# TensorE's share of a weighted row sum: from diagonal matmuls to rows scaled by ScalarE and added by accumulating transposes, 25 rows a tile instead of 21

## The chip, the cores and the metric

The kernel runs on one core of one Trainium2 chip. The metric is the device time of one execution in microseconds (us); lower is better. A core has five engines that run their own instruction streams and meet only in semaphores: TensorE (PE in the rows; PEld is its weight load), VectorE (DVE), ScalarE (ACT), GpSimd (POOL) and SyncE (SP, which only issues loads and stores here).

## What is computed

One layer on 4096 tokens of width 512, all in float32: a Mamba-2 block with a residual and a layer norm, then a block that looks up experts (PEER) with a residual and a second layer norm. The change touches only the last sum of the second block. Cut to what matters, the reference says:

```
h = silu(x @ W_up.T + b_up) @ W_down.T + b_down          # 4096 x 256
sx, sy, ix, iy = top 8 of each half key, 8 heads
sc, indices = top 8 of the 64 pair sums, 8 heads          # 64 experts a token
de, ue = down_embed[indices], up_embed[indices]           # rows of 256 and of 512
z = silu(einsum('btd,bthkd->bthk', h, de) * softmax(sc))  # 64 weights a token
out = einsum('bthk,bthkd->btd', z, ue)                    # 64 weighted rows a token
x = layernorm(x + out)
```

## The kernel before

The tokens are cut into 32 tiles of 128, one token on each partition. `tile(i, first, ahead)` stands once in every engine's program and is unrolled. In it the engines do three things at once: the expert rows of tile i-1 (`old(...)`), the up and down projection, the keys and the top-8 search of tile i, and the whole Mamba block of tile i+1. At the end of it the first rows of tile i are begun (`new(...)`). There is no scheduler: the order in which the engines take these pieces is the order of the calls in each `tile`.

**The rows.** A token has 64 picks, so a tile has 64 gathers (`gathers`, L279), each an indirect DMA issued by GpSimd that brings one row of 768 numbers (256 of `down_embed`, 512 of `up_embed`) to each partition. They land in a ring of 13 slots, and the gather of row k waits until row k-13 was used. `GROUPS` cuts the 64 rows into 22 groups (0 to 21) and gives each row a letter. VectorE makes the dot product of every row with `h` (`dot`, L1152). ScalarE turns a group's dot products into weights (`coefs`, L657: silu of the product with the softmax). Then the row's 512 numbers are added with that weight:

- a D row by VectorE, in `weigh` (L1166), two groups after its dot (`LAG`), in a running sum that lies in a PSUM bank;
- a P row by TensorE, in `weighted` (L508): ScalarE makes a 128x128 diagonal matrix of the 128 tokens' weights (L666, four buffers, `DIAGS`), and TensorE multiplies it with the row, 128x512, accumulating in PSUM bank 5 (`SUM`).

Of the 64 rows 21 are P and 43 are D. At the end `back_sum` (L1197) adds the two sums on VectorE, and `back_norm` norms and stores the tile. A P row's slot in the ring is given back by TensorE, once for each group that has P rows (`row_pe`, `signal_of`).

**What stands around it.** TensorE's order in a tile is: `xbc_proj` (L342) and `turn_xbc` (L355) of tile i+1; `turn_x1` (L452); the P rows of groups 4 to 6; `up_proj` in four parts (L465) and `turn_up` (L472) with groups 7 and 8 between; `down_proj` (L481) with groups 9 and 10 between; `turn_h` (L489), groups 11 and 12, `key_scores` (L496), `z_proj` (L362), group 13, the Mamba scan (L371 to L428) with groups 14 to 19 between, `turn_y` (L434), groups 20 and 21, `out_proj` (L444) and the first four groups of the next rows. ScalarE serves all of these: among others `xbc_copy` (L679) copies the projection out of PSUM, `inputs` (L688, L691) does so after the transposes, `turn_x1` (L779) copies `x1T` for the up projection, `skip_term` (L703) writes the eight 128x128 blocks of `xskip`, `end_decay` (L744) scales `xdec`, `state_decay` (L752) the state, and `history` (L671) moves three columns of `raw`. VectorE ends the Mamba scan of tile i+1 with `scan_out` (L1023), `scan_add` (L1030) and `scan_gate` (L1036), after group 21's dots; TensorE's `turn_y` waits for it. VectorE's `private` (L1070) adds the bias to `h` when the down projection is done; `masked_products` (L1014) is its longest single instruction.

The first lines of the old form, in `weighted` and in `coefs`:

```python
m = pe.matmul(bank[SUM][:, :], diag_c[:, (len(PE_ROWS) * t + n) % DIAGS, :], ring[:, k % RING, DP:ROW],
              start=(n == 0), stop=(n == len(PE_ROWS) - 1))
```

```python
act.activation(diag_c[:, ...], ident, ACT.Copy, scale=coef[:, k:k + 1]).then_inc(diag_ok, 1)
```

Of the kernel before, what the change touches and what calls it, by code (L numbers as in the profile page):

```python
# [25 lines left out]
P = 128  # L26
# [31 lines left out]
DIAGS = 4  # L58
GROUPS = ("DD", "PPPD", "DD", "DDD", "PPD", "DDD", "DD", "DDD", "PDDD", "DDD", "DDD", "DDDD", "PDD", "PPPD", "PP", "PDD", "PPPP", "D", "DDD", "PPPD", "D", "PDD")
# [7 lines left out]
PE_GRPS = [g for g in range(NGRP) if "P" in GROUPS[g]]  # L67
NPG = len(PE_GRPS)
assert FIRST[NGRP] == PICKS and FIRST[NEW] < RING


def signal_of(k):
    return PE_GRPS.index(max(g for g in PE_GRPS if FIRST[g] <= k)) + 1
# [6 lines left out]
def build(nc, uT, u, W_in, W_out, W_upT, W_downT, W_q, keysT, embed, consts, iota8, conv_w, conv_b,  # L80
          dt_bias, A_log, D_cols, norm_cols, b_up, b_down, out):
    with ExitStack() as ctx:
# [3 lines left out]
        def sem(name):  # L86
# [10 lines left out]
        xskip = sb("xskip", [P, KX, P])  # L97
# [44 lines left out]
        diag_c = sb("diag_c", [P, DIAGS, P])  # L142
# [8 lines left out]
        btok, cbm = bcb[:, 0, :], bcb[:, 1, :]  # L151
        y = xdt
# [13 lines left out]
        X1T, UP_BANKS, DOWN, HT, SIM_BANKS, SUM = 6, (4, 1, 7, 2), 6, 6, (7, 6), 5  # L166
# [14 lines left out]
                    1: [acc[:, 0, 0:3 * P], acc[:, 1, 0:3 * P], diag_c[:, 0:3, :].rearrange("p a b -> p (a b)")]}  # L181
# [16 lines left out]
        yT_mm, op_mm, x1T_mm, h1_mm, hp_mm, hT_mm, sim_mm, row_pe = (  # L198
            sem(n) for n in ("yT_mm", "op_mm", "x1T_mm", "h1_mm", "hp_mm", "hT_mm", "sim_mm", "row_pe"))
# [63 lines left out]
        def _(pool):  # L263
# [5 lines left out]
            def gathers(t, half, first):  # L269
                pool.wait_ge(idx_ok, t + 1)  # L270
                for k in range(PICKS):

                    j, of = (k - RING, t) if k >= RING else (max(range(k, PICKS, RING)), t - 1)
                    if k >= RING or not first:
                        if j in PE_ROWS:
                            pool.wait_ge(row_pe, NPG * of + signal_of(j))
                        else:
                            pool.wait_ge(row_used, len(DVE_ROWS) * of + DVE_ROWS.index(j) + 1)
                    pool.indirect_dma_start(  # L279
                        out=ring[:, k % RING, :], out_offset=None, in_=embed,  # L280
                        in_offset=bass.IndirectOffsetOnAxis(ap=idx[:, half, k:k + 1], axis=0))\
                        .then_inc(row_in[k % RING], 16)
# [8 lines left out]
        def _(pe):  # L291
# [220 lines left out]

            def tile(i, first, ahead):
# [60 lines left out]
                if ahead:  # L574
                    out_proj(i + 1, False, 0)
                new(0)
# [33 lines left out]
            for g in range(NEW, NGRP):  # L610
                weighted(NT - 1, g, False)

        @block.scalar
        def _(act):
# [36 lines left out]
            def coefs(t, g):  # L651
# [10 lines left out]
                for k in mine:  # L662
                    n = PE_ROWS.index(k)
# [4 lines left out]
            def history(i):  # L668

                act.wait_ge(conv_ok, PARTS * 3 * i)  # L670
                act.activation(raw[:, :, 0:TAPS - 1], raw[:, :, P:P + TAPS - 1], ACT.Copy).then_inc(hist_ok, 1)  # L671
                act.wait_ge(hist_ok, i)
                act.wait_ge(y_mm, i)

            def xbc_copy(i, part):

                act.wait_ge(xr_mm, 3 * i + part + 1)
# [143 lines left out]
            def tile(i, first, ahead):  # L821
# [10 lines left out]
                if ahead:  # L832
                    history(i + 1)
# [51 lines left out]
                if ahead:  # L885
                    state_decay(i + 1, range(NH // 2))
                    state_decay(i + 1, range(NH // 2, NH))
                    turn_y(i + 1)
                new(0, 1)
# [478 lines left out]
```

## Time and profile before

| | |
|---|---|
| time, median of 3 runs | 3187.76 us (3183.36 to 3192.43) |
| span of the profiled execution | 3168.2 us |
| what lies around the span, against the median | 19.6 us |
| busy share of the span | PE 89%, PEld 47%, DVE 88%, ACT 66%, POOL 66% |
| granted TensorE clock, mean over the span | 0.956 of full speed |
| chain that ended last, by engine | PE 57%, POOL 11%, DVE 10%, DMA 10%, ACT 6%, issue 6% |
| instructions | 39919 |

The page gives no separate total for the profiled execution: its own time is its span, first to last instruction, and the 19.6 us beside it is the median less the span. A busy share is an average over a tile whose parts have different limits, so the stretches of one tile are read apart. The times in the rows are us from the span's start unless ns stands beside them.

### The profile page before, as it was taken

The numbers are of one execution on the slowest core, as the hardware profiler recorded it, in microseconds if no ns is written. First come the engines' busy times: TensorE is split into PE (matmuls) and PEld (weight loads), VectorE is DVE, ScalarE is ACT, GpSimd is POOL, SyncE is SP. The second block draws the span as 40 slices with busy tenths as digits, with TensorE's granted clock in tenths as the row PEclk, the third lists the DMA queues.
The fourth block names the chain that finished last, engine by engine and source line by source line (L and its number), as shares of the span: only waits on it lengthen the run. The fifth ranks groups of instructions, "written<-read, shape, count | busy, mean of one in ns | idle before, by whom it ended". The sixth has DMA issues, their size and how long they took to land.

```text
span 3168.2 us, 39919 instructions
## 1 busy us (share of the span) xinstructions
PE 2818.4 (89%) x9216; PEld 1501.1 (47%) x9216; DVE 2783.2 (88%) x10160; ACT 2105.8 (66%) x6641; POOL 2098.0 (66%) x2056
## 2 busy tenths in 40 slices
PE   7998999999899999999999999899899999998963
PEld 4444455545454545444445444444445454444431
DVE  3488999999989899999999899898999999898987
ACT  4476766767776667776666677666676666677642
POOL 0067666677667677666667767667766666766676
PEclk9999999999999999999999999999999999999986
DMA  8078888888888788888888888888888888888888
GB/s 289 16 265 277 276 270 269 274 283 289 275 270 267 261 282 293 279 281 269 269 275 300 263 277 280 265 268 291 270 278 275 271 275 290 282 279 275 269 296 280
DMA packets 189837, 856.45 MB, mean 270 GB/s; under 512 B 36192, under 2 KB 39392, under 8 KB 189088
## 3 DMA queue, kind: packets, MB, share of 16 engines
q0 software_dynamic: 163840, 805.44, 76.5%
q1 hardware_dynamic: 19104, 34.87, 3.2%
q10 hardware_dynamic: 6656, 13.60, 1.2%
q8 instruction: 73, 1.20, 0.1%
q14 instruction: 164, 1.34, 0.1%
HBM read 845.38 MB, written 8.39 MB: 269 GB/s over the span
## 4 chain that ended last, share of the span: by engine, by line
PE 57%; POOL 11%; DVE 10%; DMA 10%; ACT 6%; issue 6%; SPq 0%; DVEq 0%; ACTq 0%; POOLq 0%
PE bank L465 14%; POOL ring L279 11%; DMA ring<-embed,idx 10%; PE bank L508 8%; PE bank L362 7%; PE bank L481 6%; PE bank L342 5%; DVE bank L1166 4%; PE bank L496 4%; PE bank L444 3%; PE bank L371 3%; ACT xc L691 3%; DVE ring L1152 2%; PE bank L472 2%; ACT raw L688 1%
## 5 line engine op out<-in xcount | busy, mean ns | idle before, releaser
L279 POOL DMA_INDIRECT ring<-embed,idx x2048 | 2096.7, 1024 | 1057.9 <-issue 544.3
L1166 DVE SCALAR_TENSOR_TENSOR bank<-ring,coef,bank 128x512 f32<-128x512 f32 x1312 | 990.8, 755 | 7.4 <-issue 0.2
L1152 DVE SCALAR_TENSOR_TENSOR ring<-ring,hcur 128x256 f32<-128x256 f32 x2048 | 827.1, 423 | 185.7 <-DMA ring<-embed,idx 182.6
L508 PE MATMUL bank<-ring,diag_c 128*128 128x512 f32 x1344 | 668.8, 628 | 119.6 <-ACT diag_c L666 103.9
L657 ACT ACTIVATE coef<-prob,zp 128x1 f32<-128x1 f32 x2048 | 459.1, 293 | 456.1 <-DVE ring L1152 454.9
L465 PE MATMUL bank<-w_up,zs 128*128 128x512 f32 x1024 | 490.4, 630 | 69.2 <-ACT zs L779 65.8
L508 PEld LDWEIGHTS bank<-ring,diag_c 128*128 128x128 f32 x1344 | 246.6, 199 | 385.8 <-issue 224.9
L465 PEld LDWEIGHTS bank<-w_up,zs 128*128 128x128 f32 x1024 | 200.7, 201 | 329.7 <-issue 238.6
L997 DVE SCALAR_TENSOR_TENSOR xc<-raw,taps,xc 128x128 f32<-128x128 f32 x960 | 266.0, 351 | 53.8 <-ACT xc L691 53.8
L342 PE MATMUL bank<-w_in,ut 128*128 128x512 f32 (+1 forms) x768 | 285.1, 524 | 4.4 <-ACT seg L679 4.3
L666 ACT ACTIVATE diag_c<-cst,coef 128x128 f32<-128x128 f32 x672 | 234.8, 394 | 49.4 <-PE bank L508 38.9
L444 PE MATMUL bank<-w_out,xdec 128*128 128x512 f32 x512 | 241.5, 627 | 1.4 <-ACT xdec L761 1.3
L786 ACT ACTIVATE h<-bank 128x512 f32<-128x512 f32 x128 | 76.2, 595 | 234.4 <-PE bank L465 234.4
L481 PE MATMUL bank<-w_down,seg 128*128 128x256 f32 x1024 | 231.6, 379 | 0.0
L362 PE MATMUL bank<-w_in,ut 128*128 128x512 f32 x512 | 226.7, 596 | 4.4 <-ACT xc L691 4.4
L342 PEld LDWEIGHTS bank<-w_in,ut 128*128 128x128 f32 x768 | 144.2, 190 | 152.4 <-issue 125.3
L481 PEld LDWEIGHTS bank<-w_down,seg 128*128 128x128 f32 x1024 | 189.6, 190 | 23.1
L1152 DVE DVE_READ_ACCUMULATOR ring<-ring,hcur 128x1 f32 x2048 | 175.2, 86 | 0.0
L444 PEld LDWEIGHTS bank<-w_out,xdec 128*128 128x128 f32 x512 | 105.6, 208 | 146.3 <-issue 125.8
L362 PEld LDWEIGHTS bank<-w_in,ut 128*128 128x128 f32 x512 | 97.8, 191 | 127.6 <-issue 127.6
L712 ACT ACTIVATE seg<-cst,cur 128x128 f32<-128x128 f32 x512 | 155.6, 390 | 0.0
L792 ACT ACTIVATE seg<-bank,bup 128x128 f32<-128x128 f32 x512 | 145.8, 373 | 14.1 <-PE bank L472 14.1
(147 smaller groups left out, 3685.1 us busy)
## 6 DMA issues: line engine op xcount, KB each, us to landing
ring<-embed,idx POOLq DMA_INDIRECT x2048, 4.6
ring<-uT SPq DMA_DIRECT2D x4, 2048.0 KB, 14.3
ut<-uT SPq DMA_DIRECT2D x32, 256.0 KB, 6.5
zs<-u SPq DMA_DIRECT2D x32, 256.0 KB, 5.7
out<-acc SPq DMA_DIRECT2D x32, 256.0 KB, 4.7
w_up<-W_upT ACTq DMA_DIRECT2D x1, 4096.0 KB, 12.7
w_in<-W_in ACTq DMA_DIRECT2D x1, 2560.0 KB, 17.0
w_in<-W_in ACTq DMA_DIRECT2D x1, 2048.0 KB, 21.5
```

Source lines behind the costliest of these rows:

```text
L279: pool.indirect_dma_start(out=ring[:, k % RING, :], out_offset=None, in_=embed, in_offset=bass.IndirectOffsetOnAxis(ap=idx[:, half, k:k + ...
L342: m = pe.matmul(bank[XR_BANKS[part]][:, 0:hi - lo], uT_v[:, k, :], w_in[:, k, DI + lo:DI + hi], start=(k == 0), stop=(k == KD - 1))
L362: m = pe.matmul(bank[Z_BANKS[b]][:, :], uT_v[:, k, :], w_in[:, k, b * BANK:(b + 1) * BANK], start=(k == 0), stop=(k == KD - 1))
L444: m = pe.matmul(bank[OP][:, :], yT[:, c * P:(c + 1) * P], w_out[:, c, :], start=(c == 0), stop=(c == KX - 1))
L465: m = pe.matmul(bank[UP_BANKS[b]][:, :], x1T[:, k, :], w_up[:, k, b * BANK:(b + 1) * BANK], start=(k == 0), stop=(k == KD - 1))
L481: m = pe.matmul(bank[DOWN][:, 0:DP], h1T[:, c, :], w_down[:, c, :], start=(c == 0), stop=(c == KU - 1))
L508: m = pe.matmul(bank[SUM][:, :], diag_c[:, (len(PE_ROWS) * t + n) % DIAGS, :], ring[:, k % RING, DP:ROW], start=(n == 0), stop=(n == len(P ...
L657: m = act.activation(coef[:, k:k + 1], prob_v[:, k:k + 1], ACT.Silu, scale=zp[:, k:k + 1])
L666: act.activation(diag_c[:, (len(PE_ROWS) * t + n) % DIAGS, :], ident, ACT.Copy, scale=coef[:, k:k + 1]).then_inc(diag_ok, 1)
L997: m = dve.scalar_tensor_tensor(out=xc[:, c, :], in0=raw[:, c, j:j + P], scalar=taps[:, c, j:j + 1], in1=xc[:, c, :], op0=ALU.mult, op1=ALU ...
L1152: m = dve.scalar_tensor_tensor(out=ring[:, k % RING, 0:DP], in0=ring[:, k % RING, 0:DP], scalar=1.0, in1=hcur[:, :], op0=ALU.mult, op1=ALU ...
L1166: dve.scalar_tensor_tensor(out=total if n == len(DVE_ROWS) - 1 else running[:, :], in0=ring[:, k % RING, DP:ROW], scalar=coef[:, k:k + 1], ...
```

## The change

P rows are done in another way. ScalarE scales the row itself by the 128 weights into one of four buffers of 128x512 (`scaled`, `BUFS`), in place of the 128x128 diagonal. TensorE adds it to bank 5 by four accumulating 128x128 transposes. Bank 5 then holds the sum transposed, so it is turned back once a tile: ScalarE copies it to `turned` (`sum_out`), TensorE transposes it into bank 2 (`turn_back`, `BACK`), and `back_sum` adds that. Signals are given row by row: a P row's ring slot is given back by ScalarE's scaling (`scaled_ok`), and a buffer by TensorE's fourth transpose (`row_pe`). Groups 6, 7, 9 and 18 have one P row more and one D row fewer: 25 P and 39 D.

To make room, `xskip` no longer has a tile of its own but lies in `raw`; `history` moves from the beginning of the tile to the end of `conv_silu`, and the waits that stood with it go to `xbc_copy` and `inputs`. `turn_xbc` gets a wait for `back_sum` because of bank 2.

```diff
-GROUPS = ("DD", "PPPD", "DD", "DDD", "PPD", "DDD", "DD", "DDD", "PDDD", "DDD", "DDD", "DDDD", "PDD", "PPPD", "PP", "PDD", "PPPP", "D", "DDD", "PPPD", "D", "PDD")
+GROUPS = ("DD", "PPPD", "DD", "DDD", "PPD", "DDD", "PD", "PDD", "PDDD", "PDD", "DDD", "DDDD", "PDD", "PPPD", "PP", "PDD", "PPPP", "D", "PDD", "PPPD", "D", "PDD")
...
# gathers (GpSimd)
-                            pool.wait_ge(row_pe, NPG * of + signal_of(j))
+                            pool.wait_ge(scaled_ok, NPR * of + PE_ROWS.index(j) + 1)
...
# turn_xbc (TensorE)
+                    if XBC_BANKS[part] == BACK and i > 2:
+                        pe.wait_ge(sum_ok, 3 * i - 8)
...
# weighted (TensorE)
-                    pe.wait_ge(diag_ok, len(PE_ROWS) * t + n + 1)
+                    pe.wait_ge(scaled_ok, NPR * t + n + 1)
                     if n == 0 and not first:
-                        pe.wait_ge(sum_ok, 3 * t - 2)
-                    m = pe.matmul(bank[SUM][:, :], diag_c[:, (len(PE_ROWS) * t + n) % DIAGS, :], ring[:, k % RING, DP:ROW],
-                                  start=(n == 0), stop=(n == len(PE_ROWS) - 1))
-                if rows_of(g, "P"):
+                        pe.wait_ge(turned_ok, t)
+                    for c in range(KD):
+                        m = pe.matmul(bank[SUM][:, c * P:(c + 1) * P], scaled[:, (NPR * t + n) % BUFS, c * P:(c + 1) * P],
+                                      ident, start=(n == 0 and c == 0), stop=(n == NPR - 1 and c == KD - 1),
+                                      is_transpose=True, skip_group_check=True)
                     m.then_inc(row_pe, 1)
+            def turn_back(t):
+                pe.wait_ge(turned_ok, t + 1)
+                for c in range(KD):
+                    m = pe.transpose(bank[BACK][:, c * P:(c + 1) * P], turned[:, c * P:(c + 1) * P], ident)
+                m.then_inc(back_mm, 1)
...
# coefs (ScalarE)
-                    if len(PE_ROWS) * t + n >= DIAGS:
-                        act.wait_ge(row_pe, NPG * (t - (n < DIAGS)) + signal_of(PE_ROWS[n - DIAGS]))
-                    act.activation(diag_c[:, (len(PE_ROWS) * t + n) % DIAGS, :], ident, ACT.Copy, scale=coef[:, k:k + 1]).then_inc(diag_ok, 1)
+                    if n >= BUFS:
+                        act.wait_ge(row_pe, n - BUFS + 1)
+                    act.activation(scaled[:, n % BUFS, :], ring[:, k % RING, DP:ROW], ACT.Copy, scale=coef[:, k:k + 1])\
+                        .then_inc(scaled_ok, 1)
+            def sum_out(t):
+                act.wait_ge(row_pe, NPR * (t + 1))
+                if t > 0:
+                    act.wait_ge(back_mm, t)
+                act.activation(turned[:, :], bank[SUM][:, :], ACT.Copy).then_inc(turned_ok, 1)
...
# back_sum (VectorE)
-                dve.wait_ge(row_pe, NPG * (t + 1))
-                dve.tensor_tensor(total, total, bank[SUM][:, :], ALU.add).then_inc(sum_ok, 1)
+                dve.wait_ge(back_mm, t + 1)
+                dve.tensor_tensor(total, total, bank[BACK][:, :], ALU.add).then_inc(sum_ok, 1)
```

Two places show how the instructions stand. TensorE from the end of the Mamba scan to the up projection: `turn_y`, the P row of group 21, `out_proj`, the three rows of group 1, `xbc_proj` and `turn_xbc`, `turn_x1`, the rows of groups 4 to 6, `up_proj`. Before:

```order
L434 MATMUL bank<-cst,xdt 128x128 x8
L508 MATMUL bank<-ring,diag_c 128x512
L444 MATMUL bank<-w_out,xdec 128x512 x8
L508 MATMUL bank<-ring,diag_c 128x512 x3
L342 MATMUL bank<-w_in,ut 128x512 x8
L342 MATMUL bank<-w_in,ut 128x256 x4
L355 MATMUL bank<-cst,seg 128x128 x10
L452 MATMUL bank<-cst,xdt 128x128 x4
L508 MATMUL bank<-ring,diag_c 128x512 x2
L465 MATMUL bank<-w_up,zs 128x512 x8
```

and with the change:

```order
L432 MATMUL bank<-cst,xdt 128x128 x8
L506 MATMUL bank<-cst,scaled 128x128 x4
L442 MATMUL bank<-w_out,xdec 128x512 x4
L514 MATMUL bank<-cst,turned 128x128 x4
L442 MATMUL bank<-w_out,xdec 128x512 x4
L506 MATMUL bank<-cst,scaled 128x128 x12
L338 MATMUL bank<-w_in,ut 128x512 x8
L338 MATMUL bank<-w_in,ut 128x256 x4
L353 MATMUL bank<-cst,seg 128x128 x10
L450 MATMUL bank<-cst,xdt 128x128 x4
L506 MATMUL bank<-cst,scaled 128x128 x12
L463 MATMUL bank<-w_up,zs 128x512 x8
```

The turning back stands between the halves of `out_proj`, and ahead of the up projection there are now three P rows (twelve transposes) instead of two: the third is group 6's.

ScalarE from group 5's weights to the first copy out of the up projection: `inputs`, `turn_x1` (which writes `x1T`, a part of `zs`), group 6's weights, the last `inputs`, `save_x1`, group 7's weights. Before:

```order
L657 ACTIVATE coef<-prob,zp 128x1 x3
L688 ACTIVATE raw<-bank 128x4x128
L691 ACTIVATE xc<-bank,cbias,taps 128x128 x4
L779 ACTIVATE zs<-bank 128x512
L657 ACTIVATE coef<-prob,zp 128x1 x2
L688 ACTIVATE raw<-bank 128x2x128
L691 ACTIVATE xc<-bank,cbias,taps 128x128 x2
L819 ACTIVATE x<-xdt 128x512
L657 ACTIVATE coef<-prob,zp 128x1 x3
L786 ACTIVATE h<-bank 128x512
```

and with the change:

```order
L664 ACTIVATE coef<-prob,zp 128x1 x3
L701 ACTIVATE raw<-bank 128x4x128
L704 ACTIVATE xc<-bank,cbias,taps 128x128 x4
L793 ACTIVATE zs<-bank 128x512
L664 ACTIVATE coef<-prob,zp 128x1 x2
L673 ACTIVATE scaled<-ring,coef 128x512
L701 ACTIVATE raw<-bank 128x2x128
L704 ACTIVATE xc<-bank,cbias,taps 128x128 x2
L833 ACTIVATE x<-xdt 128x512
L664 ACTIVATE coef<-prob,zp 128x1 x3
L673 ACTIVATE scaled<-ring,coef 128x512
L800 ACTIVATE h<-bank 128x512
```

Group 6's row is scaled (L673) behind `turn_x1`'s copy (L793) and its own two weights; group 7's behind `save_x1`.

## Rows read from the trace of the kernel before

**Rows 1.** Line 434, 240 to 2960 us: count, ns min/median/max, first and last start.

```profile
L434 PE MATMUL bank<-cst,xdt x232: 272/421/477, 263.1 to 2901.8; 128*128 128x128 f32 x116
```

**Rows 2.** Chain that ended last, 2391 to 2488: start us, us, what.

```profile
2390.99 0.43 DVE h L1070
...
2391.91 0.86 PE bank L508 x2
...
2417.07 2.88 POOL ring L279
...
2420.24 4.77 DMA ring<-embed,idx
...
2429.41 1.20 DVE xdt L1023 x2
...
2435.04 1.71 PE bank L508 x2
2436.74 7.70 PE bank L444 x16
...
2447.02 8.59 PE bank L342 x24
...
2469.88 0.44 PE bank L472 x4
...
2486.31 0.44 DVE h L1070
```

**Rows 3.** VectorE's instructions in time, 2411 to 2454 (idle before, releaser in brackets).

```profile
2416.83 2.29 DVE L1014 TENSOR_TENSOR seg<-seg,bcb 128x2048 f32<-128x2048 f32 x1
...
2422.84 0.42 DVE L1152 SCALAR_TENSOR_TENSOR ring<-ring,hcur 128x256 f32<-128x256 f32 x1 [0.98 <-DMA ring<-embed,idx]
...
2425.04 0.43 DVE L1152 SCALAR_TENSOR_TENSOR ring<-ring,hcur 128x256 f32<-128x256 f32 x1 [1.77 <-DMA ring<-embed,idx]
...
2425.39 2.33 DVE L1166 SCALAR_TENSOR_TENSOR bank<-ring,coef,bank 128x512 f32<-128x512 f32 x3
```

**Rows 4.** GpSimd's instructions in time, 2391 to 2440.

```profile
2405.92 0.94 POOL L279 DMA_INDIRECT ring<-embed,idx  x1 [3.85 <-PE bank L508]
```

**Rows 5.** ScalarE's instructions in time, 2391 to 2488.

```profile
2392.23 3.60 ACT L712 ACTIVATE seg<-cst,cur 128x128 f32<-128x128 f32 x12
...
2405.68 0.40 ACT L666 ACTIVATE diag_c<-cst,coef 128x128 f32<-128x128 f32 x1 [1.18 <-PE bank L508]
...
2416.45 1.28 ACT L666 ACTIVATE diag_c<-cst,coef 128x128 f32<-128x128 f32 x4
...
2425.08 2.00 ACT L744 ACTIVATE xdec<-xdt,decay 128x64 f32<-128x64 f32 x8
...
2451.28 0.67 ACT L657 ACTIVATE coef<-prob,zp 128x1 f32<-128x1 f32 x3 [1.32 <-DVE ring L1152]
...
2452.58 0.57 ACT L679 ACTIVATE seg<-bank 128x512 f32<-128x512 f32 x1
...
2460.83 0.53 ACT L657 ACTIVATE coef<-prob,zp 128x1 f32<-128x1 f32 x2
...
2462.16 0.70 ACT L819 ACTIVATE x<-xdt 128x512 f32<-128x512 f32 x1
2462.68 0.72 ACT L657 ACTIVATE coef<-prob,zp 128x1 f32<-128x1 f32 x3
```

**Rows 6.** TensorE's instructions in time, 2391 to 2488.

```profile
2433.07 1.97 PE L434 MATMUL bank<-cst,xdt 128*128 128x128 f32 x8 [3.87 <-DVE xdt L1036]
...
2461.05 8.83 PE L465 MATMUL bank<-w_up,zs 128*128 128x512 f32 x16 [2.19 <-ACT zs L779]
```

**Rows 7.** Chain over the whole run: the last up projection of 7.13 us.

```profile
2835.42 7.13 PE bank L465 x16
```

**Rows 8.** Windows: us, PE, PEld, DVE, ACT, POOL busy (instructions), PEclk, DMA share, GB/s.

```profile
2461.00:2465.00 4.00, 3.95 (x6) 1.67 (x7) 4.00 (x17) 2.40 (x9) 2.95 (x4) 0.65 0.81 223
...
2367.00:2371.00 4.00, 3.57 (x9) 1.66 (x10) 4.00 (x14) 2.78 (x10) 2.99 (x4) 1.00 0.79 218
```

More of the change, by code:

```diff
@@ L57 @@
 BANK = 512
-DIAGS = 4
-GROUPS = ("DD", "PPPD", "DD", "DDD", "PPD", "DDD", "DD", "DDD", "PDDD", "DDD", "DDD", "DDDD", "PDD", "PPPD", "PP", "PDD", "PPPP", "D", "DDD", "PPPD", "D", "PDD")
+BUFS = 4
+GROUPS = ("DD", "PPPD", "DD", "DDD", "PPD", "DDD", "PD", "PDD", "PDDD", "PDD", "DDD", "DDDD", "PDD", "PPPD", "PP", "PDD", "PPPP", "D", "PDD", "PPPD", "D", "PDD")
 NEW = 4
@@ L66 @@
 DVE_ROWS = [k for k in range(PICKS) if KINDS[k] == "D"]
-PE_GRPS = [g for g in range(NGRP) if "P" in GROUPS[g]]
-NPG = len(PE_GRPS)
+NPR = len(PE_ROWS)
 assert FIRST[NGRP] == PICKS and FIRST[NEW] < RING
-def signal_of(k):
-    return PE_GRPS.index(max(g for g in PE_GRPS if FIRST[g] <= k)) + 1
 def rows_of(g, kind):
@@ L96, in build @@
         ident, later, upto, ones = (cst[:, n, :] for n in range(4))
-        xskip = sb("xskip", [P, KX, P])
         iota = sb("iota", [P, TOP])
@@ L141, in build @@
         coef = sb("coef", [P, PICKS])
-        diag_c = sb("diag_c", [P, DIAGS, P])
+        scaled = sb("scaled", [P, BUFS, D])
+        turned = sb("turned", [P, D])
         st6b = sb("st6b", [P, 6])
@@ L151, in build @@
         btok, cbm = bcb[:, 0, :], bcb[:, 1, :]
+        xskip = raw[:, 0:KX, TAPS - 1:]
         y = xdt
@@ L165, in build @@
         Y_BANKS, ST_BANKS, YT_BANKS, OP, XBC_BANKS = (6, 7), (4, 1), (2, 0), 6, (7, 2, 0)
-        X1T, UP_BANKS, DOWN, HT, SIM_BANKS, SUM = 6, (4, 1, 7, 2), 6, 6, (7, 6), 5
+        X1T, UP_BANKS, DOWN, HT, SIM_BANKS, SUM, BACK = 6, (4, 1, 7, 2), 6, 6, (7, 6), 5, 2
         running = bank[3]
@@ L180, in build @@
         soft_buf = {0: [acc[:, 0, n * P:(n + 1) * P] for n in range(3)],
-                    1: [acc[:, 0, 0:3 * P], acc[:, 1, 0:3 * P], diag_c[:, 0:3, :].rearrange("p a b -> p (a b)")]}
+                    1: [acc[:, 0, 0:3 * P], acc[:, 1, 0:3 * P], scaled[:, 0, 0:3 * P]]}
         soft_tiles = {0: slice(0, DTB), 1: slice(DTB, NT)}
@@ L197, in build @@
             sem(n) for n in ("xbc_mm", "z_mm", "seg_mm", "xT_mm", "cb_mm", "yoff_mm", "y_mm", "st_mm"))
-        yT_mm, op_mm, x1T_mm, h1_mm, hp_mm, hT_mm, sim_mm, row_pe = (
-            sem(n) for n in ("yT_mm", "op_mm", "x1T_mm", "h1_mm", "hp_mm", "hT_mm", "sim_mm", "row_pe"))
+        yT_mm, op_mm, x1T_mm, h1_mm, hp_mm, hT_mm, sim_mm, row_pe, back_mm = (
+            sem(n) for n in ("yT_mm", "op_mm", "x1T_mm", "h1_mm", "hp_mm", "hT_mm", "sim_mm", "row_pe", "back_mm"))
         hist_ok, raw_ok, tap_ok, xc_ok, z_ok, am_ok, e_ok, dec_ok = (
@@ L575, in tile @@
                     out_proj(i + 1, False, 0)
+                if not first:
+                    turn_back(i - 1)
                 new(0)
@@ L611, in _ @@
                 weighted(NT - 1, g, False)
+            turn_back(NT - 1)
         @block.scalar
@@ L662, in coefs @@
                 for k in mine:
-                    n = PE_ROWS.index(k)
-                    if len(PE_ROWS) * t + n >= DIAGS:
-                        act.wait_ge(row_pe, NPG * (t - (n < DIAGS)) + signal_of(PE_ROWS[n - DIAGS]))
-                    act.activation(diag_c[:, (len(PE_ROWS) * t + n) % DIAGS, :], ident, ACT.Copy, scale=coef[:, k:k + 1]).then_inc(diag_ok, 1)
[L668 to L673, printed above, removed]
+                    n = NPR * t + PE_ROWS.index(k)
+                    if n >= BUFS:
[7 more added lines that the diff above has]
+                act.activation(turned[:, :], bank[SUM][:, :], ACT.Copy).then_inc(turned_ok, 1)
             def xbc_copy(i, part):
+                if part == 0 and i > 0:
+                    act.wait_ge(y_mm, i)
                 act.wait_ge(xr_mm, 3 * i + part + 1)
@@ L686, in inputs @@
                 at = bank[XBC_BANKS[b]]
+                if b == 0 and i > 0:
+                    act.wait_ge(hist_ok, i)
+                    act.wait_ge(y_mm, i)
                 act.wait_ge(xbc_mm, 3 * i + b + 1)
@@ L697, in conv_silu @@
                 act.activation(xc[:, :, :], xc[:, :, :], ACT.Silu).then_inc(xc_ok, 1)
+                act.activation(raw[:, :, 0:TAPS - 1], raw[:, :, P:P + TAPS - 1], ACT.Copy).then_inc(hist_ok, 1)
             def skip_term(i):
@@ L830, in new @@
                         coefs(i, g)
-                if ahead:
-                    history(i + 1)
                 old(4)
@@ L888, in tile @@
                     turn_y(i + 1)
+                if not first:
+                    sum_out(i - 1)
                 new(0, 1)
@@ L927, in _ @@
                 coefs(NT - 1, g)
+            sum_out(NT - 1)
             back_sqrt(NT - 1)
```

4 lines of the change are left out of this document (2 added, 2 removed).

## The prediction

> **What bounds the kernel now.** I read the table of busy shares first: TensorE 89%, VectorE 88%, neither full, so the end is set by hand-overs between them and not by one engine's sum. Then the chain that ended last, laid along one tile from one `private` to the next: 2390.99 to 2486.31, 95.3 us [rows 2]. The mean over 28 tiles is (2901.8 - 263.1) / 28 = 94.2 us [rows 1], so this tile stands for the rest. The chain falls into two stretches:
>
> - **Search stretch**, `private` at 2390.99 to `turn_y` at 2433.07, 42.1 us [rows 2, 6]. VectorE is what ends it: it has no gaps but two waits for gathered rows, 0.98 and 1.77 us [rows 3], and TensorE waits 3.87 us for it at the end [rows 6].
> - **Projection stretch**, 2433.07 to 2486.31, 53.2 us. TensorE runs through, but for 2.19 us before the up projection, where it waits for ScalarE's `x1T` [rows 6].
>
> A microsecond counts only if it is taken from or put on these two: TensorE's work in the first stretch and VectorE's in the second are cover.
>
> **The change part by part.**
>
> *Prices.* A P row costs TensorE 0.86 us now [rows 2]; four 128x128 transposes cost 0.44 (L472 [rows 2]). ScalarE's diagonals cost 0.31 us in a run (1.28 for four), like the 128-wide scalings of L712 (3.60 / 12 = 0.30) [rows 5]. No row scales 512 numbers by a weight per partition. The nearest is a plain 512-wide copy in SBUF, L819: 0.70 us alone, the next instruction 0.52 after its start [rows 5]. So a scaled row takes 0.52 to 0.70 in a run; I take 0.60, because the weight per partition pushes it up and overlap pulls it down, and 0.70 for one that somebody waits for. Per tile TensorE goes from 21 x 0.86 = 18.1 to 25 x 0.44 + 0.44 = 11.4 us, VectorE loses four additions of 2.33 / 3 = 0.78 us [rows 3], and ScalarE gains 25 x 0.60 + 0.52 - 21 x 0.31 = 9.0 us. The question is where these lie.
>
> *Search stretch: ring slots come free earlier.* GpSimd waits 3.85 us for group 13's rows [rows 4], which TensorE does only behind `z_proj`. ScalarE's scaling now frees them at once, so GpSimd is ahead until it needs group 16's slots for rows 61 to 63. Group 16's scaling comes earlier by the 1.18 us that a diagonal waits for a buffer [rows 5] (buffers now come free row by row) and by 0.42 for group 12's shorter row ahead of `key_scores`, later by three rows between at +0.29: 0.7 us earlier, so its first row is ready at 2416.45 - 0.7 + 0.70 = 2416.4. Gather 61 is then issued beside VectorE's L1014, where gather 59 took 2.88 us instead of 0.94 [rows 2, 3, 4]; 62 and 63 follow at 1.2 us each (0.94, and 0.29 between two: 2419.95 to 2420.24 [rows 2]), row 63 at 2421.5, landing 4.77 later [rows 2] at 2426.3. VectorE's scan could start at 2426.7.
>
> ScalarE has a say as well: `scan_out` needs the second half of `xdec`. Group 16's four rows end at 2418.2, then group 17's weight, the first `xdec` half (2.00 [rows 5]) and group 18's weights and row lead to 2421.7; group 19's dots end at 2422.1 (L1014's end, seven dots at 0.34 and an addition; a dot takes 0.42 and overlaps), its four weights take 0.85 (three take 0.67 [rows 5]), its three rows 1.9, the second half 2.00: 2426.9. So the scan starts at 2426.9 instead of 2429.41 [rows 2]: **-2.5 us**. Its floor is VectorE without the two waits and without one row of group 18: 2.75 + 0.78 = -3.5. The other end, with 0.70 a row (eight rows, 0.8): -1.7.
>
> *Projection stretch, up to `turn_xbc`.* TensorE saves 1.26 us on group 1's three rows and 0.85 on group 21's, and pays 0.44 for turning back. But the third part of `xbc_proj` needs ScalarE's copy of the first, which ended at 2453.15 [rows 5]; TensorE came for it at 2447.02 + 16 x 0.43 = 2453.9 [rows 2], so only 0.7 of this can be had. That copy now stands behind five scaled rows (+0.29 each, 1.45) and `sum_out` (0.52); against these stand ScalarE's wait of 1.32 us for VectorE's dots [rows 5] and dots that come earlier. Between -0.7 and +1.0; I take **0**.
>
> *Group 6's new row is a wait.* TensorE now does it between `turn_x1` and `up_proj`, and ScalarE makes it behind `x1T`, for which TensorE waits already. Group 6's weights end at 2461.36 [rows 5], the scaling takes 0.70 more and the four transposes 0.44: `up_proj` starts at 2462.55 instead of 2461.05. **+1.5 us**; 1.3 with a row of 0.52, 1.95 with transposes at half clock.
>
> *TensorE's clock.* After the 2.19 us wait the granted clock was 0.65 in the first 4 us of one up projection and 1.00 in another, between its levels of 1.2 and 2.4 GHz [rows 8]; the first two parts took 8.83 us or 7.13 [rows 6, 7], 18 and 9 times of the 27 in the chain: 1.1 us lost on average. The wait now grows to 2.19 + 1.05 + 0.84 (group 4's rows are shorter) = 4.1 us. After 3.87 us, at `turn_y`, eight transposes took 1.97 instead of 0.88, a row 1.71 instead of 0.86, `out_proj` 7.70 instead of 6.87 [rows 2, 6]: 2.8 us lost. 2.8 - 1.1: **+1.7 us**; 0 if the clock falls no more often than now.
>
> *Groups 7, 8, 9.* Group 9's new row +0.44; groups 7 and 8 two rows of 0.44 for one of 0.86: **+0.46**, none of it waited for on ScalarE, which has time there.
>
> *Costed at nothing.* VectorE's three other removed rows: they lie in the projection stretch, where TensorE is the bound; VectorE waits longer at `private`. `sum_out` and the turning back: `sum_out` waits for group 21's row on TensorE, and groups 0 and 1's weights are queued behind it, but they wait for VectorE's dots after the scan anyway; `back_sum` asks for the result only after the third of the new groups. `turn_xbc`'s new wait: the `back_sum` it asks for stands ahead of the `residual` on which TensorE's next `turn_x1` depends, many microseconds before. `history` in its new place: the same three columns, moved, on ScalarE ahead of the last mask copies, where it waits for TensorE next. `xskip` in `raw`: same size, same engine.
>
> *Sum.* -2.5 + 0 + 1.5 + 1.7 + 0.46 = +1.16 us a tile, 30 tiles with both stretches, +35; at the end `sum_out` and the turning back stand in the open, +1. Span 3168.2 + 36 = 3204. The median stands 19.6 us above the span: **3224 us**.
>
> **The rivals.**
>
> *A, the gathers win (faster).* The scan comes at VectorE's floor, -3.5, and the clock falls no more often than now, 0: -3.5 + 1.5 + 0.46 = -1.54, 30 tiles, -46 + 1: 3142 us. It is decided at `xdec`'s second half, which must be ready by 2425.9 (rows near 0.52), and at the granted clock of the up projection. With the clock alone it is -0.5 a tile, 3173. For it: 3.85 us of GpSimd's wait goes [rows 4], nine tiles of 27 show no loss after the same wait. Against: group 6's wait is in the program's order. 0.28.
>
> *B, ScalarE becomes the bound (slower).* At 0.70 a row: -1.7 in the search, +1.0 before `turn_xbc`, +1.6 for group 6, +1.7 clock, +0.46: +3.1 a tile, 3281 us. For it: it holds the copy that TensorE needs and `xdec`. Against: its waits of 1.32 and 1.18. 0.14.
>
> *C, transposes let the clock fall (slower).* The rows of groups 6 to 9 at half clock, 4 x 0.44 = +1.8 on top: +3.0 a tile, 3278 us. In this trace the L472 transposes between matmuls run at 0.11 each, full clock [rows 2], and no stretch holds transposes alone for long. The Trainium skill, "TensorE: Matmul & The Clock Gate", Part 4 (PE-mode transpose), says that transposes do not count as activity for the clock gate; by that rule, swapping matmuls for transposes lengthens the stretches that look idle. No run here shows it yet. 0.12.
>
> *D, the terms cancel.* Within 0.3%, which is 9.6 us or 0.3 us a tile, about what a measurement of this kernel can tell from no change. 0.12.
>
> **How the numbers follow.** My forecast has 0.34, with A 0.28, B 0.14, C 0.12, D 0.12. Slower: 0.34 + 0.14 + 0.12 = 0.60; same 0.12; faster 0.28. The range goes from A's end, 3140, to just past B and C, 3285; beyond it I leave 0.08 below and 0.10 above. The forecast's own range, with 0 to 1.7 for the clock and the bounds of the `xbc` copy, is 3175 to 3255.
>
> **What would show it.** Right: a wait on ScalarE's `scaled` of about 4 us ahead of every up projection, nearly all of them with 8.8 us or more for the first two parts; a search stretch near 39.6 us with fewer waits for gathers; GpSimd's long waits for TensorE gone; TensorE's busy time down by some 200 us and ScalarE's up by some 280 us. Wrong: up projections that start as soon after `x1T` as now; a search stretch under 39 us; or scaled rows far from 0.60 in a run.

## The result, and the profile after

The change makes the kernel slower: 3209.91 us, median of 4 runs (3207.32 to 3211.15), against 3188.62 for the kernel before (4 runs), a ratio of 1.0063 with a 95% interval of 1.0043 to 1.0083. That is 21 us where the forecast said 36, inside its range and on its side.

The head of the page of the kernel after: span, instructions, busy times.

```profile
span 3207.1 us, 44110 instructions
...
PE 2697.9 (84%) x11200; PEld 1693.6 (53%) x11200; DVE 2691.7 (84%) x10032; ACT 2412.3 (75%) x6802; POOL 2075.7 (65%) x2056
```

Before, TensorE was busy 2818.4 us and ScalarE 2105.8. So TensorE lost 121 us of work and ScalarE gained 306, and the kernel is slower all the same. The two groups of the page that hold the new form (busy, mean ns, idle before):

```profile
L673 ACT ACTIVATE scaled<-ring,coef 128x512 f32<-128x512 f32 x800 | 539.2, 715 | 14.6
...
L506 PE MATMUL bank<-cst,scaled 128*128 128x128 f32 x3200 | 501.5, 311 | 293.8 <-ACT scaled L673 293.8
```

ScalarE's rows cost 539.2 / 800 = 0.67 us of busy time each (0.72 for one alone, 0.61 for each further one in a run: three took 1.95). TensorE's cost 501.5 / 800 = 0.63: four transposes alone are busy 0.60 us at full clock, though the next work starts after 0.44, and 1.11 at half. TensorE now waits 293.8 us for them.

The same tile as in [rows 2], in the chain that ended last of the kernel after:

```profile
2394.67 0.49 ACT zs L793
2395.16 0.37 ACT coef L664 x2
2395.55 0.73 ACT scaled L673
2396.33 1.11 PE bank L506 x4
2397.44 8.79 PE bank L463 x16
...
2423.11 0.44 DVE h L1085
...
2448.11 0.73 ACT scaled L673
2449.10 2.96 POOL ring L275
```

Group 6's row is on the path as forecast: `x1T` is copied (L793), the weights and the scaled row follow on ScalarE, then the four transposes, then the up projection (L463). The transposes took 1.11 us where 0.44 was forecast, and the first two parts of the projection 8.79. TensorE's instructions in time show what stands ahead:

```profile
2396.33 1.11 PE L506 MATMUL bank<-cst,scaled 128*128 128x128 f32 x4 [4.24 <-ACT scaled L673]
...
2448.89 3.63 PE L506 MATMUL bank<-cst,scaled 128*128 128x128 f32 x16 [3.00 <-ACT scaled L673]
...
2462.93 1.97 PE L432 MATMUL bank<-cst,xdt 128*128 128x128 f32 x8 [2.65 <-DVE xdt L1051]
```

The wait of 4.24 us was put at 4.1. At `turn_y` (L432) it is 2.65 where it was 3.87 [rows 6]: the scan comes earlier. What it comes behind is the second half of `xdec` on ScalarE (L758), which ends at 2459.10; VectorE's `scan_out` (L1038) follows at once:

```profile
2457.10 2.00 ACT L758 ACTIVATE xdec<-xdt,decay 128x64 f32<-128x64 f32 x8
...
2459.19 1.29 DVE L1038 TENSOR_TENSOR xdt<-bank,decay 128x512 f32<-128x512 f32 x2 [0.80 <-issue]
```

The windows over the wait and over the projection (columns as in [rows 8]) give the granted clock, 0.72 and 0.78, between its levels of 1.2 and 2.4 GHz:

```profile
2392.00:2397.40 5.40, 1.16 (x6) 1.07 (x6) 5.13 (x18) 5.37 (x17) 3.54 (x5) 0.72 0.85 281
2397.40:2406.20 8.80, 8.80 (x19) 3.69 (x18) 8.80 (x36) 3.69 (x11) 6.01 (x7) 0.78 0.84 266
```

In the view of waits (us in total, times, longest), the kernel before had:

```profile
ACT coef L657 <- DVE ring L1152: 454.9, 285, 4.3
POOL ring L279 <- PE bank L508: 301.2, 142, 4.4
...
DVE ring L1152 <- DMA ring<-embed,idx: 182.6, 242, 3.4
```

and the kernel after:

```profile
POOL ring L275 <- DVE bank L1181: 277.9, 280, 3.3
POOL ring L275 <- ACT scaled L673: 172.0, 108, 3.4
...
ACT coef L664 <- DVE ring L1167: 147.2, 152, 4.3
...
DVE ring L1167 <- DMA ring<-embed,idx: 74.4, 127, 2.0
```

GpSimd no longer waits for TensorE, and VectorE waits 108 us less for gathered rows. That is the gain; what outweighs it lies between `turn_x1` and `private`.

The means over 27 tiles (4 to 30), worked out from the start rows of the lines that bound each stretch, us. "Before" is the profile of the rows above, "again" a second one (below); `x1T` to up is from the end of ScalarE's copy to the up projection, "two parts" from there to the first `turn_up`, "rest" to `private`.

| | search | `turn_y` to `turn_xbc` | to `x1T` | `x1T` to up | two parts | rest | tile |
|---|---|---|---|---|---|---|---|
| before | 41.83 | 22.16 | 5.56 | 0.05 | 7.98 | 16.61 | 94.18 |
| before, again | 42.15 | 22.26 | 5.54 | 0.05 | 8.23 | 16.60 | 94.83 |
| after | 39.85 | 22.36 | 5.63 | 1.97 | 8.71 | 17.04 | 95.56 |
| group 6 a D row | 39.84 | 22.30 | 5.62 | 0.05 | 8.61 | 17.04 | 93.47 |
| old groups | 39.87 | 22.38 | 5.65 | 0.05 | 8.77 | 16.17 | 92.89 |
| 4 fill matmuls | 39.87 | 22.40 | 5.66 | 1.66 | 6.87 | 17.04 | 93.50 |
| 32 fill transposes | 39.80 | 22.38 | 5.64 | 1.66 | 6.87 | 17.04 | 93.39 |
| old groups, fill | 40.02 | 22.29 | 5.70 | 0.05 | 6.97 | 16.17 | 91.20 |

### The profile page after: what moved, and what is told of

Read it like the earlier page. It is cut to its first block, busy times and chain, and to the rows that moved or that the text cites. A ratio compares the mean times of both kernels' runs of the same rounds, so it can differ in the third digit from the quotient of the medians.

```text
span 3207.1 us, 44110 instructions
## 1 busy us (share of the span) xinstructions
PE 2697.9 (84%) x11200; PEld 1693.6 (53%) x11200; DVE 2691.7 (84%) x10032; ACT 2412.3 (75%) x6802; POOL 2075.7 (65%) x2056
## 4 chain that ended last, share of the span: by engine, by line
PE 41%; DVE 22%; ACT 16%; issue 9%; POOL 7%; DMA 5%; POOLq 0%; DVEq 0%; SPq 0%; ACTq 0%
PE bank L463 16%; POOL ring L275 7%; PE bank L479 7%; DVE ring L1167 5%; DVE bank L1181 5%; DMA ring<-embed,idx 5%; ACT scaled L673 4%; PE bank L360 4%; PE bank L506 3%; ACT coef L664 3%; PE bank L338 3%; PE bank L494 2%; PE bank L470 2%; DVE i L1097 1%; ACT xc L704 1%
## 5 line engine op out<-in xcount | busy, mean ns | idle before, releaser
L275 POOL DMA_INDIRECT ring<-embed,idx x2048 | 2074.5, 1013 | 1117.2 <-issue 509.6
L1181 DVE SCALAR_TENSOR_TENSOR bank<-ring,coef,bank 128x512 f32<-128x512 f32 x1184 | 890.2, 752 | 109.5 <-ACT coef L664 103.2
L1167 DVE SCALAR_TENSOR_TENSOR ring<-ring,hcur 128x256 f32<-128x256 f32 x2048 | 809.5, 420 | 76.1 <-DMA ring<-embed,idx 74.4
L506 PE MATMUL bank<-cst,scaled 128*128 128x128 f32 x3200 | 501.5, 311 | 293.8 <-ACT scaled L673 293.8
L506 PEld LDWEIGHTS bank<-cst,scaled 128*128 128x128 f32 x3200 | 434.6, 163 | 367.5 <-ACT scaled L673 335.3
L664 ACT ACTIVATE coef<-prob,zp 128x1 f32<-128x1 f32 x2048 | 449.7, 291 | 148.3 <-DVE ring L1167 147.2
L673 ACT ACTIVATE scaled<-ring,coef 128x512 f32<-128x512 f32 x800 | 539.2, 715 | 14.6
L463 PE MATMUL bank<-w_up,zs 128*128 128x512 f32 x1024 | 513.8, 655 | 3.5 <-issue 3.5
L463 PEld LDWEIGHTS bank<-w_up,zs 128*128 128x128 f32 x1024 | 211.5, 215 | 239.3 <-issue 239.3
L338 PE MATMUL bank<-w_in,ut 128*128 128x512 f32 (+1 forms) x768 | 288.5, 525 | 51.1 <-ACT seg L689 51.1
L1167 DVE DVE_READ_ACCUMULATOR ring<-ring,hcur 128x1 f32 x2048 | 168.4, 82 | 0.0
```

The lines of the kernel that those rows point to most:

```text
L275: pool.indirect_dma_start(out=ring[:, k % RING, :], out_offset=None, in_=embed, in_offset=bass.IndirectOffsetOnAxis(ap=idx[:, half, k:k + ...
L338: m = pe.matmul(bank[XR_BANKS[part]][:, 0:hi - lo], uT_v[:, k, :], w_in[:, k, DI + lo:DI + hi], start=(k == 0), stop=(k == KD - 1))
L463: m = pe.matmul(bank[UP_BANKS[b]][:, :], x1T[:, k, :], w_up[:, k, b * BANK:(b + 1) * BANK], start=(k == 0), stop=(k == KD - 1))
L506: m = pe.matmul(bank[SUM][:, c * P:(c + 1) * P], scaled[:, (NPR * t + n) % BUFS, c * P:(c + 1) * P], ident, start=(n == 0 and c == 0), sto ...
L664: m = act.activation(coef[:, k:k + 1], prob_v[:, k:k + 1], ACT.Silu, scale=zp[:, k:k + 1])
L673: act.activation(scaled[:, n % BUFS, :], ring[:, k % RING, DP:ROW], ACT.Copy, scale=coef[:, k:k + 1])\
```

## The experiments

Each ratio is against runs of the kernel before on the same chip (3192 to 3196 us), with its 95% interval.

**1. The kernel before, unchanged.**

> The kernel before, unchanged, for a second profile. The profiled span of before (3168.2) stands 20 us under the median of its runs, that of the change (3207.1) only 2 under. If what lies around a span is always near 2 us, the first profile of before was a quicker execution than its median one, this span comes out near 3185, and the search and projection stretches together are 0.5 us a tile longer than the 94.2 read. If the 20 us lie around the span, it comes out near 3168 with a time near 3188.

3190.62 us over 10 runs (3179.4 to 3200.26), ratio 0.9994 [0.9973, 1.0014]; the profiled run took 3188.24, its span 3186.4. So 1.8 us lie around a span, as after the change (3208.88 less 3207.1). The first profile of before was a quicker execution, not one with 19.6 us around its span. Against the second, the change adds 20.7 us of span, and 0.73 us a tile.

**2. Group 6 without its P row.**

> The changed kernel with group 6 as two D rows again (24 P rows instead of 25; VectorE adds that row). Theory of the wait: the up projection starts as soon as x1T is there, so the 1.97 us between x1T's end and the up projection's start fall to 0.05, and the first two up parts and first transposes go from 8.71 us back towards 7.98; the added VectorE row (0.75 us) lies in the projection stretch and is hidden. That is 2.4 to 2.7 us a tile, 30 tiles: 70 to 80 us off the span, to about 3132. Rival (ScalarE is the bound): x1T itself comes later or the search stretch grows by as much, under 1 us a tile, at or above 3180. Rival (only the scaling of VectorE's share counts): slower than the changed kernel, above 3207.

```diff
-... "PD", "PDD", "PDDD", ...
+... "DD", "PDD", "PDDD", ...
```

3149.89 us, 0.9866 [0.9834, 0.9898]. One row of 25 costs 60 us: 2.09 us a tile, of which 1.92 between `x1T` and the up projection. The other 24 rows in the new form are faster than the kernel before. The 60 us are less than the 70 to 80 expected, because the two parts came back only to 8.61 us and not to 7.98. Without the row TensorE still waits 3.11 us for `x1T` in every tile, where it waited 2.19 before, and behind that wait the two parts took 6.97 us in 7 of the 27 tiles, 8.5 to 8.7 in 11 and 9.8 to 10.0 in 9. Two such tiles, in TensorE's instructions in time (busy time runs 0.16 us past the first `turn_up`):

```profile
2255.30 7.13 PE L463 MATMUL bank<-w_up,zs 128*128 128x512 f32 x16 [3.11 <-ACT zs L793]
...
2346.90 10.10 PE L463 MATMUL bank<-w_up,zs 128*128 128x512 f32 x16 [3.11 <-ACT zs L793]
```

The granted clock over the first is 1.00, over the second 0.70. So most of what the two parts grew by, 0.63 of 0.73 us a tile, is there without group 6's row.

**3. Group 6's row moved behind the first two parts of the up projection.**

> The changed kernel with one move on TensorE: the row of group 6 is added after the second part of the up projection instead of ahead of the first. All 25 P rows stay, and every engine has the same instructions. Theory of the wait: the same 1.9 us of waiting and the lower clock behind it go, but the row's 0.44 us stays in the stretch: 2.2 us a tile, 3207 - 66 = about 3141. Rival (it is the number of rows, not the place): no change, 3200 to 3210.

```diff
-                old(4, 5, 6)
+                old(4, 5)
                 up_proj(i, 0, first, ahead)
                 up_proj(i, 1, first, ahead)
+                old(6)
```

3130.41 us, 0.9793 [0.9759, 0.9826], runs from 3122.63 to 3145.06. The 25th row costs next to nothing there: the profiled run, the slowest of the four, has a tile of 93.57 us against 93.47 in experiment 2, and by the medians the kernel is 19 us faster than without the row; no execution near that median was profiled. Its place was the cost and not its work.

**4. The new form with the old groups, 21 rows.**

> The new way of adding P rows, but with the groups of before: 21 P rows. Theory: besides group 6's wait (2.4 to 2.7 us a tile) group 9's row leaves the projection stretch (0.44), and group 18's leaves the chain on ScalarE that ends in xdec's second half (0.6 to 0.7): 3.5 to 3.8 us a tile, about 3207 - 110 = 3097, faster than before as well. Rival (VectorE needs the relief of four rows, 3.0 us a tile): the search stretch grows instead, and the time comes out above that of the kernel with only group 6 put back.

```diff
-GROUPS = (... "PD", "PDD", "PDDD", "PDD", ... "PDD", "PPPD", "D", "PDD")
+GROUPS = (... "DD", "DDD", "PDDD", "DDD", ... "DDD", "PPPD", "D", "PDD")
```

3127.18 us, 0.9785 [0.9751, 0.982]. The search stretch is as short as after the change, so the gain there is the new form's and not that of the four more rows. Groups 7 and 9 cost 0.87 us a tile in the rest of the projection (17.04 against 16.17), two rows at 0.44. The time is 30 us above the 3097 expected: group 18's row, put at 0.6 to 0.7 us on ScalarE, gave nothing in the search stretch, and the two parts stayed at 8.77 us. With experiments 1 and 2 the change comes apart, to the few us by which chips differ: the new form -63 us (3190.6 to 3127.2), three more rows +23 (to 3149.9), group 6's +60 (to 3209.9).

**5 and 6. TensorE kept busy ahead of group 6's row**, by unused matmuls or unused transposes.

> The changed kernel with four unused 128x512 matmuls a tile on TensorE (constants, into a bank that the up projection overwrites) between group 4's rows and group 6's, where it waits some 4 us for ScalarE's scaled row. They add 3.4 us of TensorE's work in that wait and nothing to the output. Theory of the clock: the granted clock stays at full through the wait, the first two up parts and first transposes fall from 8.71 to about 7.0 us, and group 6's row from 1.1 to 0.5: about 2.2 us a tile, 3207 - 66 = 3141. Rival (the low clock of that stretch costs nothing, because what follows waits for something else): within 10 us of 3207.

> The same fill with 32 unused 128x128 transposes in place of the four matmuls, as long on TensorE (32 x 0.11 = 3.5 us at full clock) and nothing in the output. If transposes hold the clock as matmuls do, the result is that of the fill by matmuls. If they do not count as activity (the rule of the Trainium skill that the prediction cites), the first two up parts stay at 8.7 us or more, the fill itself runs partly at half clock and overshoots the wait: 0 to 2 us a tile slower than the changed kernel, 3207 to 3270.

```diff
-                old(4, 5, 6)
+                old(4, 5)
+                if ahead and not first:
+                    for n in range(4):
+                        pe.matmul(bank[4][:, :], ident, w_in[:, n, 0:BANK], start=True, stop=True)
+                old(6)
```

The other kernel has 32 transposes of `ident` there, 128x128. Matmuls: 3150.0 us, 0.9857 [0.9827, 0.9886]. Transposes: 3145.97 us, 0.9847 [0.9818, 0.9876]. TensorE's instructions in time with the transposes (L539):

```profile
2435.53 3.66 PE L539 MATMUL bank<-cst 128*128 128x128 f32 x32
2439.94 0.66 PE L506 MATMUL bank<-cst,scaled 128*128 128x128 f32 x4 [0.74 <-ACT scaled L677]
2440.43 7.03 PE L463 MATMUL bank<-w_up,zs 128*128 128x512 f32 x16
```

The two parts of the projection run in 6.87 us in all 27 tiles of both kernels, with a clock over the span of 0.949 and 0.956 against 0.919. So the loss behind the wait is the clock, worth 8.71 - 6.87 = 1.84 us a tile, and transposes hold the clock here as well as matmuls do. By the rule of the Trainium skill, "TensorE: Matmul & The Clock Gate", Part 4 (PE-mode transpose), they would not; for these float32 transposes the trace disagrees.

**7. Both halves of `xdec` ahead of groups 18 and 19's weights on ScalarE.**

> The changed kernel with one move on ScalarE: the second half of xdec is made right behind the first, ahead of the weights and scaled rows of groups 18 and 19. In the changed kernel the scan starts 0.1 us behind xdec's second half in every tile (36.1 us after the search stretch begins). Theory: that half is what ends the search stretch; with it out of the way the scan waits for the last gathered row or for VectorE's own work, 34.8 to 35.6 us: 0.5 to 1.2 us a tile, 3207 - 15 to 36. Rival (the last gathered rows end at the same time): no change, 3200 to 3210.

```diff
                     end_decay(i + 1, range(NH // 2))
+                    end_decay(i + 1, range(NH // 2, NH))
                 old(18, 19)
-                if ahead:
-                    end_decay(i + 1, range(NH // 2, NH))
                 old(20, 21)
```

A miss: 3224.22 us, 1.0081 [1.0054, 1.0108], slower than the change. `xdec` ends 4.4 us earlier after `private` (31.57 against 35.98), the scan starts only 0.57 earlier, and `turn_xbc` comes 1.44 us later after `turn_y`, so the path from `private` to it is 0.9 longer. In the waits the loss shows where TensorE asks for `xbc_copy` (L689); with `xdec` early:

```profile
PE bank L338 <- ACT seg L689: 82.7, 30, 4.1
...
PE bank L432 <- DVE xdt L1050: 36.1, 31, 2.5
```

After the change these two were 51.1 and 82.8 us: a wait was moved from one place to the next. The copy itself starts as late as after the change, 59.79 us after `private` on average against 59.76. So the earlier scan only lengthens TensorE's wait for it, from 1.75 to 2.80 us, and behind that wait the third part of `xbc_proj` lost the clock: it took 1.83 us in all 27 tiles after the change, here 2.5 to 3.6 in 13 of 27, 2.57 on average. That is 0.74 of the 0.9 us by the trace; no run held the clock there. A quick tile and a slow one of this run, with a granted clock of 1.00 and 0.52:

```profile
2405.33 1.99 PE L338 MATMUL bank<-w_in,ut 128*128 128x256 f32 x8 [3.29 <-ACT seg L689]
...
2595.00 3.54 PE L338 MATMUL bank<-w_in,ut 128*128 128x256 f32 x8 [2.42 <-ACT seg L689]
```

**8. Old groups, `xdec` early and three fill matmuls.**

> Three of the above together: the groups of before (21 P rows) in the new way, xdec's second half early, and three unused matmuls a tile ahead of the up projection (they change nothing in the output). If the terms add up: from 3126, less 0.5 to 1.2 us a tile for xdec and about 1.7 for the clock: 3126 - 66 to 87, about 3050. If the clock does not matter: 3090 to 3111.

3101.22 us, 0.9695 [0.9662, 0.9729]. Better than each alone, but the terms do not add up to the 3050 expected: the time lies in the range given for a clock that does not matter, though the clock was held (6.97 us for the two parts). `turn_xbc` is again 1.0 us later than without the move of `xdec`: the copy starts 0.54 us later after `private` than in experiment 9, and the third part of `xbc_proj` takes 2.33 us against 1.90.

**9. Old groups and three fill matmuls, `xdec` in place.**

> The new way with the groups of before (21 P rows) and three unused matmuls a tile ahead of the up projection; xdec's halves stay in their places. If moving xdec forward is what made the combined kernel's stretch before turn_xbc 1 us longer, this one has 22.4 us there, 6.97 for the first two up parts and 39.85 in the search stretch: 91.2 us a tile, 3126 - 54 = about 3072. Rival (the fill itself delays the copies before turn_xbc): 23.3 us there, as in the combined kernel, and about 3100.

3078.84 us, 0.9636 [0.9612, 0.966]: 3.6% under the kernel before, the best of the study. Against experiment 4 the fill gives 48 us. TensorE's instructions in time (L539 is the fill):

```profile
2359.20 1.09 PE L432 MATMUL bank<-cst,xdt 128*128 128x128 f32 x8 [2.81 <-DVE xdt L1054]
...
2383.69 2.74 PE L539 MATMUL bank<-w_in,cst 128*128 128x512 f32 x6
2386.98 7.13 PE L463 MATMUL bank<-w_up,zs 128*128 128x512 f32 x16 [0.55 <-ACT zs L796]
...
2450.26 1.97 PE L432 MATMUL bank<-cst,xdt 128*128 128x128 f32 x8 [2.88 <-DVE xdt L1054]
```

Of the wait for `x1T` 0.55 us are left, and the clock stays up. The first and the last row bear on another place: `turn_y` ran at full clock once and at half clock once behind nearly the same wait, yet `turn_xbc` came 22.1 us after it in most tiles of either kind, 1.09 or 1.97. By that a fill there has little to win; no run tried one.

**10. The change, but ring slots given back by TensorE.**

> The changed kernel with one wait of GpSimd's gathers changed: a P row's ring slot is given back when TensorE has added the row, no longer when ScalarE has scaled it (still row by row). Theory of the gathers: the search stretch is shorter in the changed kernel because slots come free ahead of TensorE; without that GpSimd waits for TensorE behind z_proj again, and the search stretch grows from 39.85 towards 41.8 us: 1 to 2 us a tile, 3207 + 30 to 60. Rival (the stretch is shorter because TensorE's rows are shorter, or VectorE's fewer): no change, 3200 to 3210.

```diff
-                            pool.wait_ge(scaled_ok, NPR * of + PE_ROWS.index(j) + 1)
+                            pool.wait_ge(row_pe, NPR * of + PE_ROWS.index(j) + 1)
```

3344.95 us, 1.0458 [1.0424, 1.0491]: some 130 us slower than the change, more than expected. Its waits:

```profile
POOL ring L275 <- PE bank L506: 534.5, 189, 9.7
...
DVE ring L1167 <- DMA ring<-embed,idx: 366.6, 367, 5.3
```

The second line was 74.4 us. The early return of the slots carries the new form; without it the tile grows by 4.8 us (100.34), most of it in the search stretch (1.24), up to `turn_xbc` (2.23) and in the rest of the projection (1.47).

**11. Experiment 9 with groups 16 and 17's weights and rows ahead of `skip_term` on ScalarE.**

> The kernel with the groups of before and the fill, and one more move on ScalarE: the weights and scaled rows of groups 16 and 17 come ahead of the eight blocks of the skip term (2.3 us). Theory: rows 61 to 63 and all gathers behind them wait for group 16's scaling; 2 us earlier there shortens the way from the beginning of the search stretch to turn_xbc of the next tile by 0.5 to 2 us a tile: 15 to 60 us under the kernel without the move. Rival (xdec's second half, which now starts no earlier, or the scan's products, which wait for the skip term, end the stretch): no change or up to 1 us a tile slower.

```diff
+                old(16, 17)
                 if ahead:
                     skip_term(i + 1)
-                old(16, 17)
```

A miss: 3091.57 us, 0.9668 [0.9641, 0.9694], 13 us slower than 9. GpSimd's wait for scaled rows halves (122.4 to 63.4 us), but its wait for VectorE's rows grows (202.1 to 323.9), the search stretch stays as long (40.11 us against 40.02), and `turn_xbc` comes 0.54 us later:

```profile
POOL ring L275 <- DVE bank L1184: 323.9, 297, 4.3
...
POOL ring L275 <- ACT scaled L676: 63.4, 143, 1.1
```

The copy is not what delays `turn_xbc`: it starts 59.61 us after `private` against 59.76 in experiment 9. The third part of `xbc_proj` took 2.6 to 3.5 us in 17 of 27 tiles, 2.66 on average against 1.90, at a granted clock of 0.50 in a slow tile and 1.00 in a quick one, both behind a wait of 2.17 us. Why the clock fell in one and not in the other stays open.

## Why the prediction was right, and where its steps were off

By the same first profile, span to span, the sum was +36 us and the measurement +38.9. Its terms, per tile (the second number against the second profile of before where it differs):

- **Search stretch**, forecast -2.5: -1.98 (-2.30). The mechanism held: `scan_out` starts 36.1 us after `private`, 0.12 behind the second half of `xdec`, forecast 35.9 (2426.9 less 2390.99). By the prices that the text names, group 19's dots end at 2422.28 and not at 2422.1, and the term would have been -2.3; the gather issued beside VectorE's longest instruction took 2.96 us, forecast 2.88. GpSimd's waits for TensorE are gone, and experiment 10 shows what that is worth.
- **Up to `turn_xbc`**, forecast 0: +0.20 (+0.10), between the ends of -0.7 and +1.0; from there to `x1T` another +0.07.
- **Group 6's wait**, forecast +1.5: +1.92. Where the clock is held it is 1.66 - 0.05 = 1.61; the remaining 0.31 is the transposes at half clock, which the text had as its other end, 1.95. Experiments 2 and 3 show that it is the row's place.
- **TensorE's clock**, forecast +1.7: +0.73 (+0.48). The largest mis-sized term. The price of 2.8 was taken from `turn_y`, whose transposes, row and `out_proj` all pay. The projection's two parts lost 1.84 us a tile after the change (experiments 5 and 6) and 1.01 before (7.98 less the 6.97 of its quick tiles). A loss of 2.8 is possible there, as single tiles of experiment 2 show (9.98 against 6.97), but it is not what the change paid. That the clock now falls in every tile was right: the two parts took at least 8.31 us in all 27. The row's 1.05 us in the wait decided little of it: the two parts were slow in 16 of the 27 tiles behind 2.19 us, in 20 behind the 3.11 us without the row (experiment 2).
- **Groups 7 to 9**, forecast +0.46: +0.43.

Over 30 tiles the measured terms give (95.56 - 94.18) x 30 = +41 us against the first profile and (95.56 - 94.83) x 30 = +22 against the second, for spans that differ by 38.9 and 20.7. That the forecast's 36 comes so near the first is in part luck: the clock was put 0.97 us too high, and the search stretch, the way to `x1T` and group 6's wait together 1.21 too low. Against the second, more usual execution, 36 is 15 too many.

**The step that failed**, beside the size of the clock's term, is the last one: "The median stands 19.6 us above the span". Where a profiled run's own time is given beside its span, 1.8 us lie between them, before and after the change; most of the 19.6, then, was a quick execution of before. Its span of 3168.2 lies under the lowest of the ten runs of experiment 1, 3179.4. A sum made against it stands on a tile some 0.65 us too short. The difference put back at the end is 17.8 us too much: 3204 and 1.8 are 3206, near the measured 3209.9, and 3224 is 14 above it. The forecast's own range has a slip as well: 3175 at its lower end has the clock at 0 alone; with the copy's -0.7 it would be 3152.

Of the busy times, ScalarE's came near (+280 forecast, +306 measured), TensorE's not: -200 forecast, -121 measured. 800 rows at 0.63 instead of 0.44 us are 152 us more; the old rows, too, were busy longer than the 0.86 us assumed (668.8 / 672 = 1.00 on the page of before), 91 us the other way. What is left, some 20 us, is about what the up projection's matmuls took more (513.8 against 490.4).

**The rivals.** A: the gathers did win 2 us a tile, but `xdec` was not ready early enough for VectorE's floor of -3.5. With `xdec` 4.4 us earlier (experiment 7) the scan still started only 2.6 us sooner than before (35.5 us after `private` against 38.1), and the wait moved to `xbc_copy`. B: the scaled rows took about the 0.60 us assumed in a run, not 0.70, and ScalarE's waits for dots fell from 454.9 to 147.2 us; it is nearer to being the bound, but TensorE's order, not ScalarE's sum, set the loss (experiment 3). C: of its rows only group 6's ran at half clock, behind the wait; groups 7 to 9 cost +0.43, and experiment 6 refutes the rule behind it for these transposes. D: the terms do nearly cancel, at 0.63%, but measurably do not.

## What to carry to other kernels

When an engine's work on a row is cut in half, ask first when its buffer comes free and then what stands ahead of each row in the program's order: here the earlier slot was the gain, and one row of 25 placed behind the copy that everything waits for undid nearly all of it. Where TensorE must wait a few microseconds ahead of a long stretch on the path, a few unused matmuls or transposes that end inside the wait hold its clock. Where another engine sets the end of the stretch, the same trick should win little; that is read from the rows of experiment 9, no run tried it. Work made earlier is a gain only if what follows comes earlier too: `xdec` made early lengthened the next wait, and the clock behind it fell. Before a sum is set against one profile, check whether that execution is typical: the profile's own time and the spread of several runs say so.

## What was not expected of the hardware

- 32 float32 transposes in a row held the full clock as matmuls do: 6.87 us for the two parts behind either, against 8.71 without.
- The length of a wait alone does not tell the clock behind it: `turn_y` took 1.09 us behind 2.81 us and 1.97 behind 2.88 (experiment 9), and the two parts of the projection 6.97 or up to 9.98 behind the same 3.11 (experiment 2). Behind the wait for `x1T` before the change, the projection took 8.83 us in some tiles and 7.13 in others [rows 6, 7].
- An indirect gather's issue on GpSimd that begins during VectorE's 128x2048 multiply is held until its end. In the traces of before and after, all 62 issues that begin 0.05 us or more into the multiply end 0.81 to 0.82 us behind it, however late they begin; the 12 of before that begin ahead of it, or in its first 0.03 us, took 0.94 to 1.05 us. No run took the multiply away.
- Executions of the same program differ by as much as the effect under study: 3179 to 3200 us over ten runs of the kernel before, while the best version's four lie within 3.4 us.
